# A two-layer transformer block on one core: shared expert halves first, transposed down projections, and extra matmuls in the feed-forward

**Trace summary.** How to read it: one execution, slowest core, us unless ns; L and a number is a source line. 1 busy time by engine, 2 the same in 40 slices (tenths; PEclk the granted TensorE clock), 3 DMA queues, 4 the chain that set the end, 5 groups by cost and what they waited for, 6 DMA issues and landing times. The chain is left out here.

```text
span 3711.6 us, 47650 instructions
## 1 busy us (share of the span) xinstructions
PE 3282.2 (88%) x18000; PEld 1806.5 (49%) x18000; DVE 2360.6 (64%) x4399; ACT 1807.3 (49%) x2578; POOL 542.9 (15%) x990
## 2 busy tenths in 40 slices
PE   5998789989999869998999986998898988799899
PEld 3444432368644343236864443323786444422378
DVE  4855678546685567845667546884566744688355
ACT  2564546633345454663344545466334554546532
POOL 0111010014111101002401110100341011010033
PEclk8898879979989888998998987899898998889989
DMA  3211011013021101102312110110231111021032
GB/s 125 44 33 36 1 31 31 9 58 110 19 53 24 36 1 35 35 1 68 105 26 41 23 36 1 36 35 1 82 92 39 36 18 33 3 42 27 1 98 87
DMA packets 119367, 149.24 MB, mean 40 GB/s; under 512 B 25446, under 2 KB 77160, under 8 KB 118836
## 3 DMA queue, kind: packets, MB, share of 16 engines
q1 hardware_dynamic: 119115, 145.95, 16.4%
HBM read 75.46 MB, written 4.46 MB: 22 GB/s over the span
## 5 line engine op out<-in xcount | busy, mean ns | idle before, releaser
L728 DVE TENSOR_REDUCE small<-psum 128x1 f32<-128x512 f32 (+6 forms) x1856 | 1148.2, 657 | 320.0 <-PE psum L601 281.5
L694 ACT ACTIVATE work<-psum 128x1024 f32<-128x1024 f32 (+5 forms) x1024 | 921.2, 935 | 496.1 <-PE psum L628 255.9
L601 PE MATMUL psum<-work 96*128 96x512 bf16 (+4 forms) x2688 | 720.4, 338 | 95.3 <-DVE xn L746 32.6
L1688 PE MATMUL psum<-rounded_work 128*128 128x512 f32 (+1 forms) x3456 | 622.8, 343 | 4.4 <-ACT work L1752 4.4
L624 PE MATMUL psum<-work 99*128 99x512 bf16 (+4 forms) x2048 | 588.7, 372 | 8.7 <-DMA work<-work 6.8
L1688 PEld LDWEIGHTS psum<-rounded_work 128*128 128x128 f32 x3456 | 544.8, 194 | 81.3 <-ACT work L1752 6.3
L601 PEld LDWEIGHTS psum<-work 96*128 96x128 bf16 x2688 | 244.5, 103 | 643.8 <-DVE small L728 364.1
L656 PE MATMUL psum<-work 128*32 128x512 f32 (+4 forms) x4480 | 542.6, 536 | 1.6 <-ACT work L694 1.4
L624 PEld LDWEIGHTS psum<-work 99*128 99x128 bf16 (+1 forms) x2048 | 182.5, 99 | 212.9 <-ACT work L694 62.7
L1760 ACT CAST rounded_work<-work 128x512 fp32r<-128x512 f32 x144 | 89.3, 620 | 354.0 <-DVE work L1795 325.3
L758 POOL CAST small<-small 128x16 bf16<-128x16 f32 x96 | 18.8, 196 | 1363.9 <-issue 977.7
(11 more groups left out here) (275 smaller groups left out, 3911.6 us busy)
## 6 DMA issues: line engine op xcount, KB each, us to landing
work<-work SPq DMA_DIRECT2D x320, 192.0 KB, 4.2
work<-combine SPq DMA_DIRECT2D x64, 512.0 KB, 4.0
work<-in_w_gate SPq DMA_DIRECT2D x64, 128.0 KB, 3.5
work<-in_w_up SPq DMA_DIRECT2D x64, 128.0 KB, 3.4
work<-in_w_down SPq DMA_DIRECT2D x64, 128.0 KB, 3.8
work<-in_x SPq DMA_DIRECT2D x10, 512.0 KB, 4.8
out<-x SPq DMA_DIRECT2D x8, 512.0 KB, 3.1
work<-work SPq DMA_DIRECT2D x64, 28.9 KB, 2.0
```

The source lines that it names most:

```text
L601: ins = nc.tensor.matmul(dst[:, c * n:(c + 1) * n], A.q_pair[0:ROWS, slot, h, P * i:P * (i + 1)], A.k_of(pair, h)[0:ROWS, s0:s0 + n], star ...
L694: nc.scalar.activation(probs[0:size, n % 4, :, 0:P * many], banks(2 * (n % 2), 2)[0:size, :, 0:P * many], ACT.Exp, scale=DH ** -0.5).then_ ...
L728: nc.vector.tensor_reduce(tops[:, pair % 2, places[0]:places[-1] + 1:step], src, AX.X, ALU.max) \
L1688: ins = nc.tensor.matmul(dst, a_parts[i], b_parts[j], start=start and n == 0, stop=stop and n == 2, skip_group_check=True)
```

**Timings so far.**

- time, median of 3 runs: 3712.49 us (3710.86 to 3713.92)
- profiled execution: its time, its span: 3712.91 us, 3711.6 us
- PE busy: 3282.2 us (88%)
- DVE busy: 2360.6 us (64%)
- ACT busy: 1807.3 us (49%)
- POOL busy: 542.9 us (15%)

**Reference program.**

```python
# first layer's feed-forward: rows and weights are quantised before each product
h = bit_linear(x, w1)                    # 256 -> 1024
h = silu(depthwise_conv1d(h))            # three taps along the sequence
out = bit_linear(h, w2)                  # the rows of h are quantised by their largest magnitude

# second layer's mixture of 16 experts, 2 chosen per row, and a shared expert
logits = flat @ router_w.T
topk_scores, topk_idx = top_k(logits + router_bias, 2)
combine = scatter(softmax(topk_scores))  # row x expert
hidden = silu(flat @ gate[e]) * (flat @ up[e])
out = sum_e combine[:, e] * (hidden @ down[e])
out = out + (silu(flat @ sh_gate.T) * (flat @ sh_up.T)) @ sh_down.T
```

**Patch.**

- Experts are renumbered: both halves of the shared expert come first (numbers 0 and 1), the 16 routed ones after them. Units 0 to 3 need no routing weights. The routing products on PE move from before unit 0 to just before unit 2, and the turning of the routing weights from unit 2 to unit 4. Sixteen small DVE instructions that build the weights become four.
- Unit 0 needs only the first 512 rows cut, unit 1 the others; the first rows are turned and cut within the last steps of the cross attention. The first weights are loaded and cut earlier, in a part of memory that the cross attention no longer takes.
- The down product has the down matrix as weights and 512 hidden columns as the moving side: 6 matmuls of 512 columns. The sums then have the output columns on the partitions, so at the end they are copied to SBUF, transposed on PE (16 transposes) and added to x.
- In the feed-forward, 7, 12 and 14 matmuls whose result nobody reads are put on PE before three pieces of its work; two sets of transposes and the reductions after them change places; the last of eight hidden blocks is rounded on DVE and not on ACT.

```diff
+        def busy_tensor(n):
+            for _ in range(n):
+                nc.tensor.matmul(bank(6).rearrange("p (a c) -> p a c", c=P), ident_bf[:, :], spread(ident_bf[:, :], 1, 4), start=True, stop=True, skip_group_check=True)
+
         def feed_tensor():
+            pe.wait_ge(*at("numbers_scaled"))
+            busy_tensor(7)
             for j in range(NT // 2):
                 turn_tensor("quantised", j)
...
+            pe.wait_ge(*at("convolved", NH - 2))
+            busy_tensor(12)
+            pe.wait_ge(*at("activated", NH - 1))
+            for i in range(NT):
+                ins = nc.tensor.transpose(flat_banks(4, 2)[:, P * i:P * (i + 1)], conv[:, NH - 1, P * i:P * (i + 1)], ident[:, :])
+            ins.then_inc(*up("tops_turned", 0))
             pe.wait_ge(*at("raised", NH - 2))
...
+            busy_tensor(14)
             for j in range(NT // 2):
                 turn_tensor("feed", j)
...
+        def by_scalar_rounded(mm):
+            return mm % 2 == 1 and mm < NH - 1
...
-            for mm in range(1, NH, 2):
+            for mm in range(1, NH - 1, 2):
                 act.wait_ge(*at("hidden_scaled", mm))
...
# wide_tensor
+                if i == NT:
+                    turn_tensor("wide", 0)
+                    turn_tensor("wide", 1)
...
# wide_scalar
+            turn_scalar("wide", 0)
+            turn_scalar("wide", 1)
+            round_rows(0)
             root_scalar("wide", 1)
-            for j in range(NT // 2):
-                turn_scalar("wide", j)
+            turn_scalar("wide", 2)
+            turn_scalar("wide", 3)
+            round_rows(1)
...
-        LAST = NE + 1
+        SHARED = 2
+        LAST = NE + SHARED - 1
...
-                    pool.wait_ge(*at("turned", "wide", 3))
-                if 1 <= e <= NE:
+                    pool.wait_ge(*at("out_turned", "second", 1, 1))
+                if e >= SHARED:
                     pool.wait_ge(*at(EXPERT_LOADED[e % 2], e, 2))
...
             def down(u):
...
-                for i in range(4):
-                    tile = 4 * half + i
-                    ins = product(expert_out[:, tile, :], [v[:, u % 4, P * i:P * (i + 1)] for v in (hid_high, hid_low)],
-                                  [v[e % 2][:, DOWN] for v in (high, low)], e == 0 and tile % 2 == 0, e == LAST)
+                for k in range(KD):
+                    columns = slice(DOWN.start + P * k, DOWN.start + P * (k + 1))
+                    ins = product(summed(half, k), [v[e % 2][:, columns] for v in (high, low)],
+                                  [v[:, u % 4, :] for v in (hid_high, hid_low)], e == 0, e == LAST)
                 ins.then_inc(*up("unit_down", u))
+
+            def out_rows(half):
+                pe.wait_ge(*at("turned", "sums", half))
+                if half:
+                    pe.wait_ge(*at("out_ready", "sums"))
+                for i in range(4 * half, 4 * half + 4):
+                    for k in range(KD):
+                        ins = nc.tensor.transpose(out_row(i)[:, P * k:P * (k + 1)], out_turned[:, half, k, P * (i % 4):P * (i % 4 + 1)], ident[:, :])
+                    if i % 2:
+                        ins.then_inc(*up("rows_turned", "out", i // 2))
 
             for u in range(2 * LAST + 2):
                 e, half = divmod(u, 2)
                 place = 2 * (u % 2)
-                if u == 2:
+                if u == 0:
+                    pe.wait_ge(*at("turned", "wide", 1))
+                elif u == 1:
+                    turn_tensor("wide", 2)
+                    turn_tensor("wide", 3)
+                elif u == 2:
+                    route_tensor()
+                elif u == 2 * SHARED:
                     pe.wait_ge(*at("combined"))
-                    pe.wait_ge(*at("unit_multiplied", 0))
+                    pe.wait_ge(*at("unit_multiplied", u - 2))
                     for i in range(NT):
                         ins = nc.tensor.transpose(flat_banks(0, 2)[0:NE, P * i:P * (i + 1)], comb[:, i, :], ident[:, :])
                     ins.then_inc(*up("weights_turned"))
+                    down(u - 2)
                     pe.wait_ge(*at("combine_turned"))
...
             for j in range(NT // 2):
                 pe.wait_ge(*at("unit_multiplied", 2 * LAST + j // 2))
                 turn_tensor("next", j)
+            out_rows(0)
             down(2 * LAST + 1)
+            out_rows(1)
...
# expert_vector
-            for i in range(NT):
-                for j, o in ((0, comb), (1, onehot)):
-                    ins = nc.vector.tensor_scalar(o[:, i, :], resident["iota"][:, :], chosen[:, j, i:i + 1], pr[:, 2 + j, i:i + 1],
-                                                  ALU.is_equal, ALU.mult)
+            for j, o in ((0, comb), (1, onehot)):
+                ins = nc.vector.tensor_tensor(o, spread(resident["iota"][:, :], 1, NT), spread(chosen[:, j, :], 2, NE), ALU.is_equal)
+            own(ins)
+            for j, o in ((0, comb), (1, onehot)):
+                ins = nc.vector.tensor_tensor(o, o, spread(pr[:, 2 + j, :], 2, NE), ALU.mult)
             own(ins)
...
             for i in range(NT):
-                dve.wait_ge(*at("unit_down", 2 * LAST + i // 4))
-                nc.vector.tensor_tensor(x[:, i, :], x[:, i, :], expert_out[:, i, :], ALU.add).then_inc(*up("out_ready", i))
+                if i == NT // 2:
+                    dve.wait_ge(*at("unit_down", 2 * LAST + 1))
+                    nc.vector.tensor_copy(out_turned[:, 1, 1, :], summed(1, 1)).then_inc(*up("out_ready", "sums"))
+                dve.wait_ge(*at("rows_turned", "out", i // 2))
+                nc.vector.tensor_tensor(x[:, i, :], x[:, i, :], out_row(i), ALU.add).then_inc(*up("out_ready", i))
```

More of the change, by code:

```diff
@@ L255, in build_program @@
         NEXT_AT = 19472
+        WIDE_AT = NEXT_AT - 8 * HALF
         x_next = work[:, NEXT_AT:NEXT_AT + NT * D].rearrange("p (i d) -> p i d", i=NT)
@@ L523, in build_program @@
         conv = area.take(NH, T)
-        area.at = 0
+        area.at = WIDE_AT
         wide_qT, wide_kT = area.take(KD, T), area.take(KD, S)
@@ L1325, in feed_tensor @@
                 ins = nc.tensor.transpose(flat_banks(0, 2)[:, P * i:P * (i + 1)], hi[:, P * i:P * (i + 1)], ident[:, :])
-            ins.then_inc(*up("tops_turned", 0))
-            pe.wait_ge(*at("activated", NH - 1))
-            for i in range(NT):
-                ins = nc.tensor.transpose(flat_banks(4, 2)[:, P * i:P * (i + 1)], conv[:, NH - 1, P * i:P * (i + 1)], ident[:, :])
             ins.then_inc(*up("tops_turned", 1))
@@ L1336, in feed_tensor @@
             for mm in range(NH):
-                pe.wait_ge(*at(QUANTISED[mm % 2], mm))
+                pe.wait_ge(*at(QUANTISED[by_scalar_rounded(mm)], mm))
                 for i in range(NT):
@@ L1383, in feed_vector @@
             own(nc.vector.tensor_scalar(q_top, q_top, 1e-5, None, ALU.max))
-            quantiser(wscale[:, 0:1])
+            quantiser(wscale[:, 0:1], "numbers_scaled")
             for i in range(NT):
@@ L1404, in feed_vector @@
             dve.wait_ge(*at("tops_turned", 0))
+            own(nc.vector.tensor_reduce(q_top, flat_banks(4, 2).rearrange("p (i b) -> p i b", i=NT), AX.X, ALU.max, apply_absolute_value=True))
+            dve.wait_ge(*at("tops_turned", 1))
             own(nc.vector.tensor_reduce(q_last, flat_banks(0, 2).rearrange("p (i b) -> p i b", i=NT), AX.X, ALU.max))
-            dve.wait_ge(*at("tops_turned", 1))
-            own(nc.vector.tensor_reduce(q_top, flat_banks(4, 2).rearrange("p (i b) -> p i b", i=NT), AX.X, ALU.max, apply_absolute_value=True))
             own(nc.vector.scalar_tensor_tensor(out=q_top, in0=q_last, scalar=1e-5, in1=q_top, op0=ALU.max, op1=ALU.max))
@@ L1412, in feed_vector @@
                 ins = nc.vector.tensor_tensor(conv[:, mm, :], conv[:, mm, :], flat_banks(6, 2), ALU.mult)
-                if mm % 2:
+                if by_scalar_rounded(mm):
                     ins.then_inc(*up("hidden_scaled", mm))
@@ L1540, in wide_tensor @@
                     ins.then_inc(*up("wide_valued", j))
-            for j in range(NT // 2):
-                turn_tensor("wide", j)
         def wide_scalar():
@@ L1593, in wide_vector @@
                     dve.wait_ge(*at("wide_added", j))
-                    norm_vector("wide", j)
+                    if j < NT - 1:
+                        norm_vector("wide", j)
+                    else:
+                        norm_stats(j, x[:, j, :])
+                        norm_variance("wide", HT, HT)
+                        rest_of_rows(0)
+                        norm_root("wide", HT, HT)
+                        for k in range(HT, NT):
+                            norm_rows("wide", k)
         plain, rounded = Area(work, PADDED), Area(rwork, words)
@@ L1608, in build_program @@
         row = [plain.take(T) for _ in range(2)]
+        x_high_at = rounded.at
         x_high, x_low = rounded.take(KD, T), rounded.take(KD, T)
@@ L1611, in build_program @@
```

(93 more changed lines are left out.)

**Forecast.** The prediction took the experts' stage to be bound by PE: 11 (down matmuls) + 8.5 (fill) + 3 (feed-forward) - 4 (tail) = 18.5 us per trip, 74 us for four, so 3638 us, range 3606 to 3670 us.

**Outcome.** The edit saved 1.7% of the run time.

The kernel after took 3650.01 us (median of 4 runs, 3647.59 to 3653.71) against 3712.65 us: a ratio of 0.9832, 95% interval 0.9815 to 0.985, 62.6 us or 15.7 us per trip.

A forecast was written before the change was run, and what follows sets the result against it.

The forecast's parts named there:

- A unit is bound by TensorE, and fewer, longer down matmuls shorten it.: Experts' stage: PE's matmuls follow each other without a pause, 4.18 us per unit; six down matmuls of 512 columns replace twelve.
- The 512-column matmul costs 0.213 us, the 256-column one 0.135, so a unit gains 0.3 us, a trip 11.: Experts' down product: 1.28 us instead of 1.6 per unit, for 36 units 11 us per trip, all on PE's path.
- The fill, the first units of the experts up to the routing weights, gives 8.5 us per trip.: Experts' start: routing-free products fit into PE's idle 6.33 and 1.09 us, first unit starts earlier; 8.5 us per trip gained.
- The feed-forward gives 3 us per trip, since DVE mostly sets the time there.: Feed-forward: PE busy 3.54 us of ten, DVE 7.38; higher clock and one rounding moved to DVE give perhaps 3 us.
- The tail costs 4 us per trip.: After the last expert matmul: copy, 16 transposes and the wait between them, estimated to add 4 us per trip.
- The strongest way to the other side: Down matmuls cost double, fill and feed-forward give nothing, tail's 4 us per trip stay: 3728 us; chance of slower 0.03.

**Why the prediction was right, and which terms were not.**

The kernel got 62.6 us faster, 3712.65 to 3650.01 us, by two causes. The one that costs most to leave out is the feed-forward's part: with it put back alone 39.8 us of the gain were lost, and with its 33 unread matmuls per trip alone left out 34.0 us. These keep TensorE at the higher clock while it waits, so that eight transposes on the way to the quantisers are done in 1.09 us and not in 1.94, and DVE waits 1.95 us for TensorE there and not 5.0. Only part of this lies in the feed-forward: its own stretch accounts for 24.9 of the 39.8 us by the traces (19.6 of the 34.0), and 11.4 us lie in the first units of the experts, whose code is the same and which met the clock another way. The other cause is the new order of the experts' stage: alone, with the rest put back, it gained 22.0 us, about as much as the feed-forward's own stretch (the parts were measured in different company and need not add up). The down projections, which the prediction put first, were worth 4.1 us (58.5 us were gained with the old ones), within what the measurement can tell from nothing.

The prediction said 3638 us, 3606 to 3670, and faster at 94%. The time lies in the range, 12 us above the middle, but by terms that were wrong in both directions and made up for each other, so that the nearness is in part luck:

- *A unit is bound by TensorE, and fewer, longer down matmuls shorten it.* Right in kind. *The 512-column matmul costs 0.213 us, the 256-column one 0.135, so a unit gains 0.3 us, a trip 11.* This step failed: it took the 1.67 us of the last twelve down matmuls as twelve equal costs (that would be 0.139 us each; 0.135 was a slip). A merged row ends with its last matmul's own end, and a single one takes 0.28 us though they start 0.12 us apart: here 0.200 us between the first two starts, ten times 0.119, and 0.279 for the last make 1.67. In the steady stretch the trace's single records start 0.227 us apart with 512 columns and 0.120 with 256, about 13 ns more each than their columns at 2.4 GHz. Six pairs fewer are worth 0.1 us: a unit went from 4.18 to 4.08 us, 3 us per trip. With the new down matmuls split into twelve of 256 columns, weights the same, a unit took 4.18 us again. In all, the new down projections were worth 4.1 us, not 28.
- On this the page "TensorE: Matmul & The Clock Gate" of the Trainium skill, in "Wait — 56ns, not 53.3ns?", gives 215.7 ns between the starts of back-to-back 512-column matmuls at the higher clock. The 0.227 us here, with a weight load of 128 fp32 columns before each, is above that; the measurement decides.
- *The fill, the first units of the experts up to the routing weights, gives 8.5 us per trip.* Roughly right, for an incomplete reason. The idle 6.33 and 1.09 us did go, and the first unit did start earlier. The new order by itself gave 22.0 / 4 = 5.5 us per trip; the stretch up to unit 4 takes 72 us where the clock stays low for 17.07 us at a time in it and 68.2 where it rises after 6.83, against 77.1 before. Three of four trips of the kernel after had the short one.
- *The feed-forward gives 3 us per trip, since DVE mostly sets the time there.* This failed: DVE itself waited for TensorE's short bursts at the lower clock, 5.2 us before and 5.0 with only the unread matmuls left out, against 1.95 us in the kernel after. The stretch itself gave 25.4 / 4 = 6.4 us per trip: 4.9 from the unread matmuls, of which this wait is 3.0, and 1.5 from the swapped transposes and the block rounded on DVE, which were not measured apart. Besides, the feed-forward's part moved the later work against the clock so that the experts' fill met the short pattern in three trips: 11.4 us more in the launch. With the old feed-forward, all four trips had the long one. That gain is luck of position and not of the feed-forward's own speed: with the old feed-forward and 0.27 us of delay per trip, two of four trips met the short pattern too.
- *The tail costs 4 us per trip.* It cost 8.7 / 4 = 2.2 us. The term was an estimate without a row of its own; the transposes ran at the higher clock, eight in 1.06 us, and the first half's copies and additions hid behind other work.
- The strongest way to the other side, at 3728 us, needed the longer down matmuls to cost twice the short ones and the new order to win nothing. The first was nearly so (0.227 against 2 x 0.120 us); the second was not, and the feed-forward gave much.

The page "TensorE: Matmul & The Clock Gate" of the Trainium skill, in Part 1, "What's actually happening", says that the default state is throttled and activity releases the throttle. The trace agrees as far as it goes: with the unread matmuls left out the sixteen transposes in the middle of the feed-forward ran at a granted clock of 0.50, and with them at 1.00.

**What to carry to other kernels.**

A stage in which the first engine seems to set the time can still be waiting for short bursts of TensorE work at the lower clock: look at the granted clock of the bursts, and put unread matmuls into the idle time ahead of them; here they stood where TensorE waited anyway. Take the price of a matmul from the spacing of starts in a steady stretch, never from a merged row's time divided by its count. And when two kernels differ in a stretch whose code is the same, compare its clock trip by trip before looking for a cause in the code.

**What the runs showed that had not been expected.**

- A pure delay of about 0.27 us per trip, put into the kernel with the old feed-forward, made it no slower and by its median 7.7 us faster (the intervals overlap): in two of four trips the experts' fill then met a clock that rose earlier (68.2 in place of 71.7 us). That kernel's runs spread from 3675.06 to 3690.66 us; that this comes from how many trips meet the short fill is likely but not shown, since one execution alone was traced. Why the work falls where it does against the clock, and why the long attention in between doesn't wash it out, stays open.
- Transposes of fp32 tiles follow the clock like other matmuls: 1.94 us for eight at a granted clock of 0.50, 1.09 at 1.00.
- Loading the same 128 x 128 weights again for the next matmul cost as much as loading others: units of 4.18 us with either.
